# Adjacency built from seven written-out edge blocks per 32 destinations, parts added from PSUM by one reduction; layer 1's context formed by way of the norm's product with the keys

**Profile.** How to read it: one execution, slowest core, us unless ns; L and a number is a source line. 1 busy time by engine, 2 the same in 40 slices (tenths; PEclk the granted TensorE clock), 3 DMA queues, 4 the chain that set the end, 5 groups by cost and what they waited for, 6 DMA issues and landing times.

```text
span 2032.5 us, 28785 instructions
## 1 busy us (share of the span) xinstructions
PE 1804.5 (89%) x8713; PEld 982.9 (48%) x8713; DVE 1255.9 (62%) x3246; ACT 464.1 (23%) x1047; POOL 941.4 (46%) x1160
## 2 busy tenths in 40 slices
PE   5889999998799999999999888888888888988777
PEld 3328877775344444444445444344443444434332
DVE  4439887874452121670214569879788797787854
ACT  2101111111210101110222233333333333333222
POOL 1008888885200000000000247777777777777773
PEclk8979999999689999999999989999999999989999
DMA  4000000000000100200000469999999999999995
GB/s 147 0 0 2 2 2 2 2 2 11 33 11 21 42 21 31 103 1 0 0 0 2 158 239 410 409 409 409 410 409 409 407 395 404 409 395 408 409 406 232
DMA packets 109160, 363.89 MB, mean 179 GB/s; under 512 B 12940, under 2 KB 18444, under 8 KB 109050
## 3 DMA queue, kind: packets, MB, share of 16 engines
q0 software_dynamic: 92160, 335.59, 41.7%
q1 hardware_dynamic: 16890, 26.84, 3.8%
HBM read 359.82 MB, written 2.56 MB: 178 GB/s over the span
## 4 chain that ended last, share of the span: by engine, by line
PE 59%; DVE 11%; DMA 11%; POOL 9%; issue 6%; ACT 1%; DVEq 1%; POOLq 0%; ACTq 0%
PE PS L1365 10%; PE PS L1592 8%; DMA ARENA<-in_L_ffn_w_dram,WREG 7%; PE PS L1451 7%; PE PS L1413 6%; POOL ARENA L610 6%; PE PS L1352 5%; PE PS L1485 4%; DMA XNT<-in_L_ffn_w_dram,WREG 3%; DVE ARENA L1188 3%; PE PS L1565 2%; PE PS L1287 2%; PE PS L1505 2%; PE PS L1473 2%; PE PS L1495 2%
## 5 line engine op out<-in xcount | busy, mean ns | idle before, releaser
L610 POOL DMA_INDIRECT ARENA<-in_L_ffn_w_dram,WREG x426 | 416.6, 978 | 449.8 <-DVE WREG L1163 301.0
L1592 PE MATMUL PS<-ARENA 128*128 128x512 f32 x852 | 410.3, 632 | 90.2 <-ACT ARENA L745 90.2
L745 ACT ACTIVATE ARENA<-ident,WREG 128x128 f32<-128x128 f32 x640 | 231.0, 396 | 528.5 <-DVE WREG L1192 339.4
L1188 DVE CUSTOM_DVE_ANT_0 ARENA<-ARENA 128x512 f32<-128x512 f32 x426 | 278.4, 689 | 81.4 <-DMA ARENA<-in_L_ffn_w_dram,WREG 80.8
L1592 PEld LDWEIGHTS PS<-ARENA 128*128 128x128 f32 x852 | 168.1, 203 | 310.5 <-issue 167.8
L549 POOL TENSOR_TENSOR XNT<-WREG,wparts 128x128 bf16 x400 | 221.1, 585 | 175.2 <-issue 145.8
L933 DVE TENSOR_SCALAR WREG<-iota,edgef,windows 128x1280 bf16<-128x1280 int16 x280 | 178.7, 694 | 18.2 <-PE PS L1365 17.6
L1365 PEld LDWEIGHTS PS<-XNT,WREG 128*128 128x128 bf16 x2800 | 164.7, 98 | 36.1 <-issue 32.3
L1365 PE MATMUL PS<-XNT,WREG 128*128 128x128 bf16 x2800 | 174.7, 220 | 0.0
L1018 DVE SCALAR_TENSOR_TENSOR X<-PS,WREG,X 128x512 f32<-128x512 f32 x70 | 52.5, 751 | 173.3 <-PE PS L1451 173.3
L593 POOL MEMSET ARENA<- 128x128 f32 x1 | 0.2, 209 | 332.8 <-DVEq L406 332.8
(11 more groups left out here) (320 smaller groups left out, 2266.4 us busy)
## 6 DMA issues: line engine op xcount, KB each, us to landing
WREG<-in_L_ffn_W_dram SPq DMA_DIRECT2D x16, 512.0 KB, 3.9
ARENA<-in_L_ffn_w_dram,WREG POOLq DMA_INDIRECT x426, 13.3
WREG<-in_L_mix_w_qkv_T_dram SPq DMA_DIRECT2D x1, 3072.0 KB, 10.4
X<-in_x_dram SPq DMA_DIRECT2D x1, 2560.0 KB, 10.3
out_dram<-X SPq DMA_DIRECT2D x9, 256.0 KB
WREG<-in_L_ffn_Wq_dram SPq DMA_DIRECT2D x1, 2048.0 KB, 7.7
XN<-in_L_ffn_w_dram,WREG POOLq DMA_INDIRECT x108, 13.3
XNT<-in_L_ffn_w_dram,WREG POOLq DMA_INDIRECT x106, 13.3
```

Source lines behind the costliest of these rows:

```text
L610: pool.indirect_dma_start(slot[n % SLOTS], None, d["L1_ffn_w"], bass.IndirectOffsetOnAxis(ap=rowid[k][:, g:g + 1], axis=0)).then_inc(s_gat ...
L745: act.activation(diag[g % 4], ident[:, :], ACT.Copy, scale=vals[:, g:g + 1]).then_inc(s_dg, 1)
L1188: last = v.tensor_tensor_reduce(out=down, in0=xcur[k], in1=down, scale=1.0, scalar=0.0, op0=ALU.mult, op1=ALU.add, accum_out=inner[:, g:g ...
L1592: last = mm(bank(6 + k), diag[g % 4], slot[(t * GPT + g) % SLOTS][:, D:2 * D], start=g == 0, stop=g == GPT - 1)
```

**Timings so far.**

- time, median of 3 (lowest to highest): 2034.65 us (2033.9 to 2035.37)
- time of the profiled execution, its span: 2034.26 us, 2032.5 us
- busy of the span: TensorE, VectorE, GpSimd, ScalarE: 89%, 62%, 46%, 23%
- one-hots of sources, VectorE L933: 280 + 120
- one-hots of destinations, GpSimd L549: 400, mean 585 ns
- chain that ended last: edge products L1365, aggregates L1352: 10%, 5%
- the same: queries L1495, keys L1505: 2%, 2%

**Computes.**

```python
def _L0_gnn_ref(X, W, edge_src, edge_dst, edge_vals):
    Z = jnp.matmul(X, W)
    msg = Z[edge_src] * edge_vals[:, None]
    agg = jax.ops.segment_sum(msg, edge_dst, num_segments=X.shape[0])
    return jax.nn.relu(agg)
...
def _L1_gnn_ref(x, edge_index, num_nodes, alpha, W, b):
    agg = jax.ops.segment_sum(x[src], dst, num_segments=num_nodes)
    ...
def _L1_mix_ref(x, w_qkv, w_out, gamma):
    qkv = jnp.einsum('bnd,hd->bnh', x, w_qkv)
    q, k, v = jnp.split(qkv, 3, axis=-1)
    q, k, v = (to_heads(q), to_heads(k), to_heads(v))
    q = jax.nn.softmax(q, axis=-1) * scale
    k = jax.nn.softmax(k, axis=-2)
    context = jnp.einsum('bhnd,bhne->bhde', k, v)
    out = jnp.einsum('bhde,bhnd->bhne', context, q)
    ...
xn = _layernorm(x, axis=-1)
x = x + _L0_gnn_ref(xn, ...) + _L0_mix_ref(xn[None], ...)[0]
...
x = x + _L1_gnn_ref(xn, edge_index, 1250, ...) + _L1_mix_ref(xn[None], ...)[0]
```

**Modification.** The written-out blocks go from eight to seven, so there are nine slots and a window has seven blocks and at least one turn of two. The first block's product starts each bank itself; one product of a single column closes the last bank. ScalarE copies only the counts. VectorE adds the three parts with one `tensor_reduce` from PSUM into A0, after the one-hots of the next window; a window's banks come free when both have read them. GpSimd only makes one-hots. The aggregates stand after other blocks.

The diff also changes layer 1's mixer: the values are no longer formed. TensorE multiplies the transposed norm by the keys (GT), and that by the value weights. Query tiles stand between the key blocks, and the transposes of the queries stand around the products of the context.

```diff
-VISITS = 8
+VISITS = 7
...
-            def add_parts(w, k):
-                st = staged[:, 960 * k:960 * k + 960].rearrange("p (s q c) -> p s q c", s=T, q=3)
-                tmp = summed[k].rearrange("p (s c) -> p s c", s=T)
-                pool.wait_ge(s_stg, w + 1)
-                pool.tensor_tensor(tmp, st[:, :, 0, :], st[:, :, 1, :], ALU.add).then_inc(s_po, 1)
-                pool.wait_ge(s_po, w + 1)
-                pool.tensor_tensor(A0v[:, :, ds(w * WIN, WIN)], tmp, st[:, :, 2, :], ALU.add).then_inc(s_stf, 1)
...
                     act.wait_ge(s_win, w + 1)
-                    act.wait_ge(s_stf, w + 1)
-                    act.activation(staged[:, 960 * k:960 * k + 960].rearrange("p (s c) -> p s c", s=T),
-                                   banks[:, :, 0:96], ACT.Copy).then_inc(s_stg, 1)
                     act.activation(A1v[:, :, ds(w * WIN, WIN)], banks[:, :, 96:128], ACT.Copy).then_inc(s_wevac, 1)
...
+            def sum_parts(w, k):
+                parts = PS[:, 1536 * k:1536 * k + NP].rearrange("p (s q c) -> p s c q", s=T, q=4)[:, :, :, 0:3]
+                v.wait_ge(s_wevac, w + 3)
+                v.tensor_reduce(A0v[:, :, ds(w * WIN, WIN)], parts, AX.X, ALU.add).then_inc(s_stf, 1)
...
                 one_hots(t * GROUP)
+                sum_parts(t * GROUP - 1, 1)
                 add_aggregate(t - 2)
                 one_hots(t * GROUP + 1)
+                sum_parts(t * GROUP, 0)
                 aggregate_statistics(t - 2)
                 one_hots(t * GROUP + 2)
+                sum_parts(t * GROUP + 1, 1)
                 one_hots(t * GROUP + 3)
+                sum_parts(t * GROUP + 2, 0)
...
+            AFTER_VISIT = [(), (0, 2, 4, 6), (1, 3, 5), (1, 3, 5)]
...
                 pe.wait_ge(s_wevac, w + 1)
-                for b3 in range(3):
-                    mm(bank(3 * k + b3, P), zero_b, zero_b, start=True, stop=False, skip_group_check=True)
+                pe.wait_ge(s_stf, w + 1)
...
-                                  ohd[o], start=False, stop=False, skip_group_check=True)
+                                  ohd[o], start=o == 0 and s % 4 == 0, stop=False, skip_group_check=True)
...
-                for b3 in range(3):
-                    last = mm(bank(3 * k + b3, P), zero_b, zero_b, start=False, stop=True, skip_group_check=True)
-                last.then_inc(s_win, 1)
+                mm(bank(3 * k + 2, 1), zero_b, zero_b[:, 0:1], start=False, stop=True,
+                   skip_group_check=True).then_inc(s_win, 1)
...
+            for t in range(2):
+                query_tile(t)
             pe.wait_ge(s_agga1, T)
-            pe.wait_ge(s_q1s, T)
...
-                for t in VALUES_AFTER[j]:
-                    if t >= 2:
-                        pe.wait_ge(s_v1c, t - 1)
-                    for i in range(KD):
-                        last = mm(bank(6 + t % 2), XNT3[:, i, P * t:P * t + P], Wq3[:, i, 2 * D:3 * D],
-                                  start=i == 0, stop=i == KD - 1)
-                    last.then_inc(s_v1, 1)
+                for t in QUERIES_AFTER[j]:
+                    query_tile(t)
...
+            for i in range(KD):
+                for t in range(T):
+                    last = mm(bank(2 + i), XN[:, D * t + P * i:D * t + P * i + P], kR1[:, D * t:D * t + D],
+                              start=t == 0, stop=t == T - 1)
+                last.then_inc(s_gx, 1)
...
             for j in range(KD):
-                for t in range(T):
-                    last = mm(bank(2, P, start=P * j), V1[:, D * t + P * j:D * t + P * j + P],
-                              kR1[:, D * t + P * j:D * t + P * j + P], start=t == 0, stop=t == T - 1)
+                for i in range(KD):
+                    last = mm(bank(6, P, start=P * j), Wq3[:, i, 2 * D + P * j:2 * D + P * j + P],
+                              GT[:, D * i + P * j:D * i + P * j + P], start=i == 0, stop=i == KD - 1)
```

More of the change, by code:

```diff
@@ L195, in gps_two_layers @@
         zero_b = XNT[:, 2560:2560 + 64].bitcast(BF16)
-        staged = XNT[:, 2624:2624 + 2 * 960]
-        summed = [XNT[:, 4544:4544 + 320], WREG[:, 2560:2560 + 320]]
         EW = [WREG[:, 0:2048], WREG[:, 2048:4096]]
@@ L236, in gps_two_layers @@
         MO = ARENA[:, 18432:23552]
-        V1 = ZF
+        GT = ZF[:, 0:KD * D]
         gam = ARENA[:, 23552:24064]
@@ L295, in gps_two_layers @@
         s_sc = sem("scalar_chain")
-        s_po = sem("window_parts_added")
         s_masks = sem("masks_built")
@@ L329, in gps_two_layers @@
         s_wevac = sem("window_banks_free")
-        s_stg = sem("window_staged")
-        s_stf = sem("window_stage_free")
+        s_stf = sem("window_parts_summed")
         s_agg = sem("aggregate_ready")
@@ L368, in gps_two_layers @@
         s_k1e = sem("key_block_exponentials")
-        s_v1 = sem("value_tile_ready")
-        s_v1c = sem("value_tile_copied")
+        s_gx = sem("norm_times_keys_ready")
+        s_gxc = sem("norm_times_keys_copied")
         s_kr = sem("key_rows_ready")
@@ L399, in gps_two_layers @@
         s_st = sem("tile_stored")
-        VALUES_AFTER = [range(0), range(0, 2), range(2, 4), range(4, T)]
+        QUERIES_AFTER = [range(2 * j + 2, 2 * j + 4) for j in range(KD)]
         HIDDEN = [(f, c) for f in range(FB) for c in CHUNKS]
@@ L540, in _ @@
             stage_barrier(pool, 0)
-            A0v = A0.rearrange("p (s n) -> p s n", s=T)
             def destinations(w):
@@ L560, in destinations @@
                         weighted(VISITS + k, edge_block(place + k, lower)).then_inc(s_rdr, 1)
-            def add_parts(w, k):
-                st = staged[:, 960 * k:960 * k + 960].rearrange("p (s q c) -> p s q c", s=T, q=3)
-                tmp = summed[k].rearrange("p (s c) -> p s c", s=T)
-                pool.wait_ge(s_stg, w + 1)
-                pool.tensor_tensor(tmp, st[:, :, 0, :], st[:, :, 1, :], ALU.add).then_inc(s_po, 1)
-                pool.wait_ge(s_po, w + 1)
-                pool.tensor_tensor(A0v[:, :, ds(w * WIN, WIN)], tmp, st[:, :, 2, :], ALU.add).then_inc(s_stf, 1)
[L570 to L577, removed]
+            with pool.Fori(0, NW) as w:
+                destinations(w)
             stage_barrier(pool, 1)
@@ L698, in _, with query_exponentials @@
                     act.activation(ZF[:, ds((pair * 2 + k) * D, D)], bank(k), ACT.Copy).then_inc(s_yc, 1)
-            with act.Fori(0, T) as t:
+            def query_exponentials(t):
                 act.wait_ge(s_q1s, t + 1)
-                act.activation(QR[:, ds(t * D, D)], QR[:, ds(t * D, D)], ACT.Exp).then_inc(s_q1e, 1)
+                act.activation(QR[:, D * t:D * t + D], QR[:, D * t:D * t + D], ACT.Exp).then_inc(s_q1e, 1)
+            for t in range(2):
+                query_exponentials(t)
             for j in range(KD):
@@ L705, in _ @@
                                bias=kneg1[:, j:j + 1], accum_out=ksum1[:, j:j + 1]).then_inc(s_k1e, 1)
-                for t in VALUES_AFTER[j]:
-                    act.wait_ge(s_v1, t + 1)
-                    act.activation(V1[:, D * t:D * t + D], bank(6 + t % 2), ACT.Copy).then_inc(s_v1c, 1)
+                for t in QUERIES_AFTER[j]:
+                    query_exponentials(t)
             with act.Fori(0, T // 2) as pair:
@@ L712, in _ @@
                     act.activation(kR1[:, ds((pair * 2 + k) * D, D)], bank(k), ACT.Copy).then_inc(s_krc, 1)
+            for i in range(KD):
+                act.wait_ge(s_gx, i + 1)
+                act.activation(GT[:, D * i:D * i + D], bank(2 + i), ACT.Copy).then_inc(s_gxc, 1)
             qT3 = qT1.rearrange("p (j n) -> p j n", j=KD)
@@ L951, in aggregate_statistics @@
                 link(row_statistics(t))
-            with v.Fori(0, 2 * GROUP) as w:
-                one_hots(w)
+            A0v = A0.rearrange("p (s n) -> p s n", s=T)
+            def sum_parts(w, k):
+                parts = PS[:, 1536 * k:1536 * k + NP].rearrange("p (s q c) -> p s c q", s=T, q=4)[:, :, :, 0:3]
+                v.wait_ge(s_wevac, w + 3)
+                v.tensor_reduce(A0v[:, :, ds(w * WIN, WIN)], parts, AX.X, ALU.add).then_inc(s_stf, 1)
+            one_hots(0)
+            one_hots(1)
+            sum_parts(0, 0)
+            with v.Fori(1, GROUP) as pair:
+                for k in range(2):
+                    one_hots(pair * 2 + k)
+                    sum_parts(pair * 2 + (k - 1), 1 - k)
             with v.Fori(2, T) as t:
@@ L957, in _ @@
                 one_hots(t * GROUP)
+                sum_parts(t * GROUP - 1, 1)
                 add_aggregate(t - 2)
                 one_hots(t * GROUP + 1)
+                sum_parts(t * GROUP, 0)
                 aggregate_statistics(t - 2)
                 one_hots(t * GROUP + 2)
+                sum_parts(t * GROUP + 1, 1)
                 one_hots(t * GROUP + 3)
+                sum_parts(t * GROUP + 2, 0)
             link.leave(T - 2)
+            sum_parts(NW - 1, 1)
             for t in (T - 2, T - 1):
@@ L1052, in _, with shift_queries @@
```

(50 more changed lines are left out.)

**Effect.** New time over old: 1.0042, so close to no change.

The changed kernel took 2044.46 us (median of 8, 2039.2 to 2046.61), the kernel before 2035.01 us (median of 8, 2033.19 to 2036.14): a ratio of 1.0042, 95% interval 1.0031 to 1.0053. It is slower by some 9 us. The profiled execution, 2039.48 us, is one of its shorter ones; its span is 2037.6 us, 5.1 us over that of before.

A forecast was written before the change was run, and what follows sets the result against it. VectorE was to become the adjacency's limit at 31.6 us per four windows, level with TensorE. Savings of 25 us there and 8 us in the mixer made 33 us: 2002 us, 1988 to 2018 in 8 of 10 cases.

The forecast's parts named there:

- those that touch ten now need eleven; I estimate five of the 40, 0.6 us per four windows: Adjacency, TensorE: windows touching ten blocks need eleven products instead of ten; five of 40 windows estimated, 0.6 us per four windows.
- a reduction at 2.5 us that makes VectorE the limit: Adjacency: strided reduction far below one element a cycle, VectorE 37 us per four windows, kernel about 2055 us; slower: chance 0.05.
- dropping the zero products saves 0.35 us a window: Adjacency, TensorE between windows: of 0.64 us from closing zero products to the next first block, 0.35 us would go.
- VectorE becomes the limit, at 31.6 us per four windows: Adjacency: one-hots 24.1 us, four reductions 4.6, other 1.4, issue 1.5 make 31.6 us, level with TensorE's about 31.
- the sum for the adjacency: Adjacency: nine groups of four windows save 2.4 us each, 22 us; the first group some 3 more: 25 us.
- The mixer: Layer 1's mixer: about 5.5 us less work and some 2.5 us fewer stalls between keys, transposes and context: 8 us saved.

**Why the prediction was wrong.**

**The main cause.** The written-out blocks went from eight to seven, so a window that touches ten blocks of edges now needs a second turn of the loop. There are ten such windows among 40. The second turn refills the two slots of the first, so VectorE and GpSimd stand still until TensorE has used them, and make nothing for the next window meanwhile; TensorE then runs dry, and in half of the cases its granted clock falls behind that. With the changed kernel held to one turn a window (which leaves out the tenth block's edges) the time was 1999.77 us against 2044.46: 44.7 us for ten second turns. By the two traces some 23 us of that are idle time of TensorE, 11 us are the 20 products, and some 10 us are the same instructions taking longer, where the granted clock was 0.84 to 0.87 in five windows and 1.00 without second turns. The kernel held to one turn is 34 us faster than the kernel before (2033.88 us in those runs).

**The step that failed: "those that touch ten now need eleven; I estimate five of the 40, 0.6 us per four windows".** This charged a second turn with its two products alone, 5.6 us in all. The runs showed ten windows at 4.5 us. The count was half of the true one. More weight has what one of them costs: 1.1 us of products, which the estimate contained, and 2.3 us of idle time and 1.0 us of slower instructions, which it did not. The prediction counted the busy time of each engine, and held TensorE and VectorE against each other as if the one-hots were always made ahead. Before the change they nearly were (TensorE idled 4.0 us in front of products of the first slots, 41.0 after), since every window ran its loop exactly once (400 one-hots for 40 windows of eight blocks and a turn of two) and no slot was used twice within a window. The change took that away; that the loop over turns reuses its two slots stood in the code.

**The way to the other side that was named, a reduction at 2.5 us that makes VectorE the limit, did not come true.** Reductions of 960 elements in three strided parts took 1145 ns; 1.16 us had been forecast from those of 512 and 1250 elements. The Trainium skill, VectorE: DVE Perf Modes, has `tensor_reduce` in its plain mode for every operand (section The perf-mode tier table) and that mode at one result a cycle (section Mode 1× (REGULAR) — the baseline). Taken as one of the 960 elements a cycle at that page's 0.96 GHz, this is an estimate of 1.0 us; the measured 1145 ns are that and a fixed part. That the reduction in line is not the cause is shown from two sides. With eight blocks again and the reduction kept, the kernel took 2016.91 us, 27.6 us less than the changed kernel, despite 20 more products. With seven blocks alone in the kernel before, and no reduction, it took 2065.79 us, 31.9 us more than before.

**That dropping the zero products saves 0.35 us a window failed without deciding the result.** Between two windows TensorE loses 0.67 us now and lost 0.64 us with the six zero products. With eight written-out blocks again, so ten products a window as before, but without the zero products, four windows took 33.97 us against 33.98. The row of the first weight load puts the gap down to issue: the zero products had stood inside a pause that the start of a window has anyway.

**That VectorE becomes the limit, at 31.6 us per four windows, had the number nearly right and the engine wrong.** Four windows without a second turn took 31.85 us. TensorE was busy for 29.90 of them, and what was left were four pauses of about 0.5 us at the starts of windows; VectorE was busy for 28.79 and waited 2.5 us for TensorE. So TensorE still set the pace, and the gain of 2.1 us comes from four products of 0.56 us fewer. That the time forecast for VectorE met it is luck. So, in part, is the sum for the adjacency. From the end of the first window to the end of the last, the kernel held to one turn needed 305.4 us (158.67 to 464.03) and the kernel before 331.3 (158.84 to 490.12): 25.9 us, beside a forecast of 25 us that already had the second turns in it. Up to the end of the fifth window 7.9 us were gained, where 3 us had been forecast for the first four, and 18.0 us in the other 35 windows, where 22 us had been forecast for nine groups of four.

**The mixer was right.** Forecast 8 us, measured 7.4 us from the first query tile to the last product (134.3 to 126.9 us). The forecast had 5.5 us of it as less work, and the rows have 5.6: the product of norm and keys took 34.6 us where the values had taken 34.8, and the second step, which multiplies that by the value weights, 3.8 us where the context had taken 9.2.

**What to carry to other kernels.**

Cutting the fixed part of a loop with a variable tail trades work for turns of the tail: count from the data how many pieces now take one turn more, and price such a turn by the round trip of its buffers, not by its work (here 4.5 us against 1.1). Where producers run ahead of a consumer in program order, a slot used twice within a piece stops them for all later pieces too; what stands behind it in their order (a sum, statistics, the start of the next piece) is then in the open. In the trace this shows as a producer that waits for the consumer, followed by the consumer waiting for the producer. Most of the price can appear in the piece behind: here a window of nine blocks took 12.75 us behind one with a second turn, and 8.4 us otherwise.

**What the runs showed of the hardware that was not expected.**

VectorE's one-hots became shorter when GpSimd's sums and ScalarE's staging copies went: with the same 400 of them (eight blocks kept, the rest of the change made), those written to the first three slots took 658 ns on average instead of 794, the others 660 instead of 694. It did not shorten the windows, which TensorE paced. Most one-hots did not change, with a median of 683 ns before and 682 after; a few had been long, as in the kernel before the second of the three in the first row (1152 ns):

```profile
355.15 2.21 DVE L933 TENSOR_SCALAR XNT<-iota,edgef,windows 128x1280 bf16<-128x1280 int16 x3 [0.53 <-PE PS L1365]
355.31 1.17 POOL L568 TENSOR_TENSOR ARENA<-WREG,XNT 128x320 f32 x1 [0.21 <-POOL WREG L566]
```

In that trace 63 one-hots ran at the same time as one of GpSimd's sums and took 985 ns on average, the other 337 took 675 ns; all 35 that took over 1 us are among the 63. Those that ran beside ScalarE's staging copy and no sum (65, overlapping by over 0.2 us) took 682 ns. So the trace points to the sums; no run took them away alone. The Trainium skill, Advanced Engine Details and Errata (section GPSIMD Details), says that GpSimd shares an interface for reads and one for writes with VectorE; these numbers agree with that, but do not isolate it.

TensorE's granted clock fell behind the second turns. Of the five windows in which it was 0.84 to 0.87, four began with 3.16 us and one with 1.34 us in which TensorE had nothing to do; in the kernels with eight blocks or one turn it was 1.00 from the end of the first window to the end of the last.

The start of a window costs TensorE 0.6 to 0.7 us whether zero products stand in it or not, and VectorE up to 1.75 us of issue in the windows in which a wait for its own row statistics precedes the one-hots. As long as the one-hots are ahead, the latter is hidden; after a second turn TensorE waited for it.
